# Graph attention on one core: output steps one slot later, node values one head later, beta lowered in slot 3 of graph 0

## The edit

On ScalarE, `unit_out` (the output LayerNorm of graph b - 1) goes from slot 3 to 4, `exps` of graph b + 1 from slot 4 to 5, `out_exp` from 5 to 6, and `unit_in` of graph b + 2 from 6 to 5, right behind `exps`. On TensorE the node values of graph b + 1 go from behind head 4 (and its mask term) to behind head 5, ahead of the mask term. On VectorE `affine` goes from slot 4 to 5, `elu_upper` from 5 to 6, `elu_lower` from 6 to 7 (6 in the last graph). The subtraction of 1 from beta, with its wait for beta's load, goes from ahead of graph 0 into its slot 3. In the last graph `shifts` stands a few instructions earlier in slot 3. No operation is added or dropped.

```diff
 # TensorE
                         scores(b + 1)
+                    if front and h == 5:
+                        pe.wait_ge(m_done, b + 2)
+                        node_values(b + 1, 0, T)
                     if h in mterm_heads(b):
...
-                        elif h == 4:
-                            pe.wait_ge(m_done, b + 2)
-                            node_values(b + 1, 0, T)
 # ScalarE
-                    if post and h == 3:
+                    if post and h == 4:
                         step = lambda: unit_out(b - 1)
-                        at = 4
-                    if front and post and h == 4:
-                        step = lambda: exps(b + 1, 1 - p)
-                        at = 4
+                        at = 3 if front else 2
                     if front and not post and h == 6:
                         step = lambda: unit_in(b + 2)
-                    if post and h == 5:
+                    if front and post and h == 5:
+                        step = lambda: (exps(b + 1, 1 - p), unit_in(b + 2) if ahead else None)
+                        at = 2
+                    if post and h == 6:
                         step = lambda: out_exp(b - 1)
-                    if ahead and post and h == 6:
-                        step = lambda: unit_in(b + 2)
...
                     elif front:
-                        gen(b + 1, 1 - p, h + 2 - H, step)
+                        gen(b + 1, 1 - p, h + 2 - H, step, at)
+                    elif step:
+                        step()
 # VectorE
-            dve.wait_ge(affine_ld, 2 * 16)
-            v.tensor_scalar(bet[:, :], bet[:, :], -1.0, None, ALU.add).then_inc(bet_done, 1)
+            def lower_beta():
+                dve.wait_ge(affine_ld, 2 * 16)
+                v.tensor_scalar(bet[:, :], bet[:, :], -1.0, None, ALU.add).then_inc(bet_done, 1)
...
+                    if h == 3 and not front:
+                        shifts(b - 1, 1, p_roots, p_shift)
...
-                    if h == 3 and post:
+                    if h == 3 and not post:
+                        lower_beta()
+                    if h == 3 and post and front:
                         shifts(b - 1, 1, p_roots, p_shift)
...
-                    if h == 4 and post:
-                        affine(b - 1)
                     if h == 5:
                         if post:
-                            elu_upper(b - 1)
+                            affine(b - 1)
                         if front:
                             values(b + 1, 1 - p)
                     if h == 6 and post:
+                        elu_upper(b - 1)
+                    if h == (7 if front else 6) and post:
                         elu_lower(b - 1)
```

## The computation

```python
h = jnp.maximum(_layernorm(x, axis=-1), 0.0)
Wh = (h @ W).reshape(Bx, Nx, H, HEAD_DIM)
s1 = jnp.einsum('bnhd,d->bnh', Wh, a1)
s2 = jnp.einsum('bnhd,d->bnh', Wh, a2)
e = s1[:, :, None, :] + s2[:, None, :, :] + edge_emb[edge_types]   # edge_types = adj
e = jnp.where(e > 0, e, 0.2 * e)
e = jnp.where((adj == 0)[..., None], jnp.float32(-1000000000.0), e)
alpha = jax.nn.softmax(e, axis=2)
o = jnp.einsum('bijh,bjhd->bihd', alpha, Wh).reshape(Bx, Nx, OUT_F)
mu = jnp.mean(o, axis=-1, keepdims=True)
var = jnp.mean(jnp.square(o - mu), axis=-1, keepdims=True)
hn = (o - mu) * jax.lax.rsqrt(var + LN_EPS) * ln_gamma + ln_beta
out = x + jax.nn.elu(hn)
```

## The kernel as it stood

| what | value |
|---|---|
| median of 3 runs | 545.88 us |
| profiled execution | 544.54 us, span 542.7 us |
| VectorE (DVE) busy | 463.9 us, 85% |
| ScalarE (ACT) busy | 455.9 us, 84% |
| TensorE matmuls (PE) busy | 424.3 us, 78% |
| GpSimd (POOL) busy | 362.2 us, 67% |
| VectorE idle before the mask product (L727) | 34.5 us, 33.7 of it for ScalarE's tiles |
| chain that ended last | DVE 30%, ACT 25%, issue 25%, PE 14%, POOL 5% |

### Its profile

How to read it: one execution, slowest core, us unless ns; L and a number is a source line. 1 busy time by engine, 2 the same in 40 slices (tenths; PEclk the granted TensorE clock), 3 DMA queues, 4 the chain that set the end, 5 groups by cost and what they waited for, 6 DMA issues and landing times.

```text
span 542.7 us, 15615 instructions
## 1 busy us (share of the span) xinstructions
PE 424.3 (78%) x6544; PEld 400.6 (74%) x6544; DVE 463.9 (85%) x736; ACT 455.9 (84%) x548; POOL 362.2 (67%) x200
## 2 busy tenths in 40 slices
PE   0946999796969869699778969698696989697950
PEld 0635999696868869588777968688695978697940
DVE  4158799996999879996999969998899969996896
ACT  3597989997999789998899879997899989991902
POOL 3048599999375864988478783769568783868401
PEclk9976999889888979799798899999798899897985
DMA  6577419285232922356141941338221421200021
GB/s 115 85 309 87 164 80 156 81 200 114 79 119 77 162 79 80 120 159 99 59 156 43 206 107 79 119 91 148 79 98 59 161 80 79 79 2 1 2 79 39
DMA packets 14387, 56.00 MB, mean 103 GB/s; under 512 B 1584, under 2 KB 1968, under 8 KB 10224
## 3 DMA queue, kind: packets, MB, share of 16 engines
q1 hardware_dynamic: 12144, 46.62, 23.4%
q0 software_dynamic: 2176, 8.39, 15.6%
HBM read 75.71 MB, written 4.46 MB: 148 GB/s over the span
## 4 chain that ended last, share of the span: by engine, by line
DVE 30%; ACT 25%; issue 25%; PE 14%; POOL 5%; DVEq 1%; POOLq 0%; ACTq 0%
ACT g L601 17%; DVE g L727 8%; PE acc L503 7%; DVE sumg L731 5%; POOL g L384 4%; ACT agg L645 3%; ACT xn L637 3%; DVE xp L839 2%; PE mps L524 2%; DVE xp L836 1%; DVE summ L746 1%; DVE agg L873 1%; PE fps L471 1%; DVE stats L880 1%; DVE stats L756 1%
## 5 line engine op out<-in xcount | busy, mean ns | idle before, releaser
L384 POOL TENSOR_SCALAR g<-s1bc,bigs 128x1024 uint8<-128x1024 f32 x161 | 300.7, 1867 | 113.2 <-PE acc L503 81.0
L601 ACT ACTIVATE g<-s1bc,bigs 128x1024 fp8e4<-128x1024 f32 x335 | 352.9, 1134 | 0.0
L503 PE MATMUL acc<-xp,g 128*128 128x102 bf16 x4096 | 224.7, 219 | 43.3 <-DVE sumg L731 33.2
L503 PEld LDWEIGHTS acc<-xp,g 128*128 128x128 fp8e4 x4096 | 218.6, 103 | 47.0 <-issue 46.4
L727 DVE TENSOR_TENSOR g<-g,mask 128x2048 uint32<-128x2048 uint32 x64 | 152.1, 2377 | 34.5 <-ACT g L601 33.7
L524 PE MATMUL mps<-xp,mask 128*128 128x136 bf16 x1536 | 120.5, 239 | 14.9 <-DVE summ L746 13.9
L524 PEld LDWEIGHTS mps<-xp,mask 128*128 128x128 fp8e4 x1536 | 115.0, 100 | 16.4 <-issue 16.4
L372 POOL TENSOR_TENSOR rs<-var,minus_half 128x8 f32<-128x8 f32 x16 | 53.4, 3338 | 52.0 <-DVE var L888 42.0
L731 DVE TENSOR_REDUCE sumg<-acc 128x272 f32<-128x816 f32 x64 | 63.9, 999 | 0.0
L645 ACT ACTIVATE agg<-agg,shift,rs 128x128 f32<-128x128 f32 x60 | 24.0, 480 | 45.2 <-DVE shift L766 45.2
L490 PE MATMUL fps<-w_sb,hT 128*128 128x128 f32 x128 | 25.4, 379 | 23.3 <-DVE m_bc L802 23.3
(11 more groups left out here) (77 smaller groups left out, 320.2 us busy)
## 6 DMA issues: line engine op xcount, KB each, us to landing
s1bc<-s_rows SPq DMA_DIRECT2D x32, 1024.0 KB, 5.3
adj<-in_adj_dram POOLq DMA_DIRECT2D x8, 1024.0 KB, 16.7
x_res<-in_x_dram SPq DMA_DIRECT2D x9, 512.0 KB, 3.7
x_ln<-in_x_dram SPq DMA_DIRECT2D x7, 512.0 KB, 4.5
out_dram<-x_res SPq DMA_DIRECT2D x7, 512.0 KB, 4.3
out_dram<-x_res SPq DMA_DIRECT2D x2, 256.0 KB, 2.0
s_rows<-sT SPq DMA_DIRECT2D x8, 32.0 KB
w_sb<-in_L_gnn_W_dram SPq DMA_DIRECT2D x1, 64.0 KB, 3.6
```

What stands on the lines that cost most here:

```text
L384: pool.tensor_scalar(gu8[:, h % NG, j, :], s1bc[:, h, :], BIG, bigs2[p][:, j, h:h + 1], ALU.mult, ALU.add).then_inc(gen_pool, 1)
L503: last = nc.tensor.matmul(acc[h % 2][:, t, 0:CP].rearrange("p (a c) -> p a c", a=PARTS), g8[:, h % NG, j, t * P:(t + 1) * P], xp16[p][:, j ...
L601: nc.scalar.activation(g8[:, h % NG, j, :], s1, ACT.Relu, bias=bigs2[p][:, j, h:h + 1], scale=BIG, saturate=False).then_inc(gen_act, 1)
```

## Forecast, written ahead of the run

No engine was taken as full; waits in slots 3 and 4 cost most, with the fuller engine's busy time as bound. 545.9 - 20 (six graphs) - 3.5 (beta) = 522.4, rounded up to 523 us, range 514 to 534.

## On the chip

Faster: a run takes 4.4% less time than it did.

The changed kernel takes 521.43 us, the median of 4 runs (520.67 to 523.36), against 545.8 us before (4 runs, 545.32 to 546.0). The ratio is 0.956, 95% interval 0.9532 to 0.9589: 24.4 us faster. Executions of one kernel differ by some us, and the two profiled ones (523.36 and 544.54 us) lie 21.2 us apart, so windows cut from their traces add up to 21 us and not to 24.4.

The account below looks back on a forecast made before the run.

Parts of the forecast that it names:

- the 4.49 us it could give back: Middle graphs: VectorE's stand before mask product 5, which it can get back in each of graphs 1 to 6 if ScalarE keeps up.
- The gain per graph, forecast as 3.3 us: Graphs 1 to 6: net gain after new waits, 3.3 us a graph, 20 us for six.
- mask product 7 (of head 7) waiting behind the input LayerNorm: ScalarE carries the next LayerNorm (3.2 us) ahead of head 7's last tiles, so this product may wait some 1 to 2 us.
- The way to 549 us: Steps moved into slots 5 to 7 delay mask products 7 and 0, some 5 us a graph; slower given chance 0.05.
- ScalarE's wait for the exponents counted as part of the loss: Slots 3 and 4 of a middle graph: ScalarE stands 2.35 us for the exponents, part of the knot delaying VectorE and TensorE.
- TensorE's 4.17 us before the node values: Middle graph: TensorE stands 4.17 us for the row maximum, part of the knot; node values go behind head 5.
- Beta, forecast as 3.5 us: Graph 0: VectorE stands 7.46 us for beta; head 0 starts nearly 7 us sooner, ScalarE's tiles then limit, about 3.5 stays.
- The tail behind the last graph's first combine, forecast as 0: Last graph: bound by its tail, so gain counted as 0, at most 1 us.
- The ceiling: Middle graphs: the fuller engine's busy time, 57.6 of 63 us, allows at most 5.4 us a graph, 32 us.

## Review

### Why the prediction was right

Forecast were 523 us, with 514 to 534 as the range; 521.43 was measured.

- **The main cause.** The output LayerNorm on ScalarE stood ahead of the last two tiles of head 5 and needed a shift that VectorE makes only just before it masks head 5. The path from the shift over the LayerNorm and two tiles back to VectorE took 5.4 us, VectorE had 0.9 us of work meanwhile, and so it stood about 4.5 us in each middle graph, 26.7 us over the six between the first combine of the first and of the last finish; after the change it stands 0.5 us. That step moved alone into the kernel before gave 524.87 us against 546.19; put back alone in the changed kernel it gave 543.91. The prediction named this wait and the 4.49 us it could give back, but gave ScalarE's waits for the shift and for the exponents together as its cause.
- **The gain per graph, forecast as 3.3 us:** it was 3.17 in the profiled executions (375.24 to 356.21 us over six). The amount was right, the deduction was not, and that it came out at the same size is luck. I took off 1 to 2 us for mask product 7 (of head 7) waiting behind the input LayerNorm, and no such wait shows in the changed kernel. What took its place is 0.8 us a graph of longer VectorE instructions (busy 341.68 to 346.37 us over six) and 0.4 us of other small waits (26.2 us of waits won, idle down by only 23.7). The longer instructions do not hang on the gain: with the LayerNorm alone put back VectorE was busy 346.33 us too, and the six graphs took 379.85 us, 4.6 us more than before the change; with the LayerNorm alone moved it was busy 347.67 us in 357.56 us.
- **The way to 549 us,** that steps moved into slots 5 to 7 would delay mask products 7 and 0 by some 5 us a graph: it did not come about, as all waits of mask products for ScalarE's tiles sum to 0.5 us over the six graphs.
- **ScalarE's wait for the exponents counted as part of the loss:** wrong. With the LayerNorm alone moved, ScalarE still waited up to 3.7 us for them, 11.7 us in the whole run, and 21.3 us were gained all the same. The exponentials' move matters beside the later affine: with the exponentials alone put back into the changed kernel it took 529.64 us, and mask products waited 10.1 us for ScalarE's tiles over the six graphs instead of 0.5. That it is the affine which makes the difference is read from the rows and was not shown by a run of its own.
- **TensorE's 4.17 us before the node values, named as one of the losses:** a symptom. The node values' move alone gave 544.17 us against 546.04, and TensorE's idle time before the heads rose from 33.2 to 53.2 us.
- **Beta, forecast as 3.5 us:** lowered in slot 3 alone it gave 4.7 us (541.38 against 546.04; 3.4 to 6.8). In the changed kernel's profile the first combine comes 2.5 us sooner, but its first graph's values were also ready 1.1 us later (last split at 34.47 against 33.38 us), and over four profiled kernels of each sort it is 4.4 us. The mechanism was as said: the first mask product came sooner, by 5.7 us (43.42 to 37.75 us) where nearly 7 had been forecast, and the tiles limited the heads behind it. Partly they were GpSimd's (2.32 us), where I had named only ScalarE's.
- **The tail behind the last graph's first combine, forecast as 0:** 66.29 us before, 66.69 after. VectorE had a wait of 4.4 us before a mask product there too, and it went, but the same idle time stands elsewhere (12.8 us before, 13.2 after): its waits for TensorE's mask terms rose from 2.7 to 7.4 us. A wait that is taken away is a gain only where no other engine holds the loop.
- **The ceiling:** I took the fuller engine's busy time, up to 5.4 us a graph. VectorE is now busy 97% of the middle graphs (346.37 of 356.21 us), so waits have little left to give there.
- TensorE's granted clock isn't the cause: it was 0.893 in the profile before and 0.914 after, but again 0.893 with the LayerNorm alone moved, in a profiled execution of 525.53 us.

The LayerNorm's move and beta's without the others were not run together. By sums the rest brings nothing that these runs can tell: 546 - 21.3 for the LayerNorm - 4.7 for beta is 520, and the full change measures 521.4.

### What to carry to other kernels

Where two engines of about equal load feed each other in fixed orders, look for a step whose operand comes late from the consumer and that stands ahead of what this consumer needs next; put that next product first, then the step. Price it by the whole path from the operand to the product less the work the consumer has meanwhile (5.4 - 0.9 us here), not by the wait shown at the step, which was 3.06 us before and 6.58 us with the LayerNorm put back, while VectorE's wait was 4.49 and 4.50 us. A wait that stays is free only while the other engine has work of its own to do meanwhile, as the rows of the exponentials suggest: when one of such a pair moves, look at the other.

### What the runs showed of the hardware

Some VectorE instructions take up to about 0.9 us longer at some places. In the changed kernel's trace 64 of them last over 0.3 us longer than the shortest with the same line and shape, in that of the kernel before 50, and each of them starts while GpSimd has a tile under way. The same exponent step in the kernel before, behind GpSimd's tiles, and in the changed one, beside them:

```profile
322.39 2.38 POOL L384 TENSOR_SCALAR g<-s1bc,bigs 128x1024 uint8<-128x1024 f32 x2
...
324.98 0.19 DVE L818 TENSOR_SCALAR expo<-expo 128x64 f32<-128x64 f32 x1
```

```profile
308.11 6.82 POOL L384 TENSOR_SCALAR g<-s1bc,bigs 128x1024 uint8<-128x1024 f32 x4
...
310.71 1.03 DVE L818 TENSOR_SCALAR expo<-expo 128x64 f32<-128x64 f32 x1
```

The addition of beta went from 1.23 to 2.02 us in the same manner. The sums over the three parts, which read TensorE's results, did not lengthen: 999 ns in the mean of a graph before, 998 after. GpSimd's tile takes 1.11 us at the shortest and 2.11 us in the mean of the changed kernel (1.87 before). So the two engines seem to take turns at something.

The Trainium skill, SBUF — State Buffer, section "SBUF: two separate sides", says that VectorE and GpSimd share one pair of ports as an exclusive lock: a GpSimd operation, or a VectorE operation in a mode that uses both its ports or with two SBUF inputs (against a GpSimd operation that reads SBUF), holds it for the whole instruction if it starts first, and the other stands. The rows agree as far as they go: the lengthening, at most 0.9 us, is less than one tile of 1.11 us. No run here took GpSimd's tiles away to show it. If it is so, it accounts for VectorE's 4.7 us more of busy time over six graphs by where its steps fall against GpSimd's tiles. A fuller schedule is not needed for it: with the LayerNorm alone put back VectorE's busy time was 346.33 us as well, and GpSimd's 271.82 us, as before the change (271.74).
